# Smaller expert tiles and a reordered start of the second cross attention in a six-stage Perceiver kernel

### Which function is being tuned?

```python
# second cross attention
qh = einsum('nqhd,ed->nqhe', q, Wq); kh = einsum('nkhd,ed->nkhe', k, Wk); vh = einsum('nkhd,ed->nkhe', v, Wv)
energy = where(mask == 0, -1e20, einsum('nqhd,nkhd->nhqk', qh, kh))
attention = softmax(energy / 16, axis=3)
x = x + einsum('nhqk,nkhd->nqhd', attention, vh).reshape(N, qlen, 256) @ Wo.T + bo
...
# experts, on the normalised x of 256 tokens; w1 (1024, 8, 256), w2 (256, 8, 1024)
probs = softmax(einsum('bsd,ed->bse', x, gate_w))
topk_probs, topk_idx = top_k(probs, 2)
oh = one_hot(topk_idx, 8)
h = gelu(einsum('bsd,fed,bske->bskf', x, w1, oh) + b1[topk_idx])
y = einsum('bskf,def,bske->bskd', h, w2, oh) + b2[topk_idx]
x = x + sum(y * topk_probs[..., None], axis=-2)
```

### What was edited?

CAP becomes 112. The pick matrix stays 128 columns wide and its last CAP columns are used, so the gather product is as wide as before; the gathered tokens that are copied out of PSUM, the hidden layer's columns, the activations, the split of the hidden layer, and the weights of the output layer shrink to 112. The limit beyond which the second pass runs becomes 112 as well. In the second cross attention VectorE writes the third and fourth query remainder behind the maxima of tiles 0 and 1, and no longer one behind each.

```diff
--- before.py
+++ after.py
@@ -54,7 +54,7 @@
 TILES_D = B * H1 // 2
 SLOTS = 4
 SLOTS_C = 8
-CAP = P
+CAP = 112
 KD_AHEAD = 2
 KEYS_VECTOR = 6
 DQ_BANKS = (6, 7, 4, 5)
@@ -357,7 +357,11 @@
         flat_xnt = xnt[:, :, :, :].rearrange("p a k n -> p (a k n)")
         xg = flat_xnt[:, 0:KC * E * CAP].rearrange("p (k e n) -> p k e n", k=KC, e=E)
 
-        pick = nc.alloc_sbuf_tensor_at("sb_pick", [P, T, E, CAP], F32R, offset=at_xnt + 4 * 2048)
+        pick = nc.alloc_sbuf_tensor_at("sb_pick", [P, T, E, P], F32R, offset=at_xnt + 4 * 2048)
+        def gathered(i):
+
+            return bk(i).rearrange("p (e n) -> p e n", n=P)[:, :, P - CAP:P]
+
         place_t = nc.alloc_sbuf_tensor_at("sb_place_t", [P, E, T * P], F32R, offset=at_pt)
         yg = nc.alloc_sbuf_tensor_at("sb_yg", [P, 2, 2, C], F32R, offset=at_pt + 4 * 2048)
         xs = nc.alloc_sbuf_tensor_at("sb_xs", [P, 2, T, C], F32R, offset=at_pt + 4 * 3072)
@@ -944,7 +948,7 @@
             act.activation(gt, bk(4)[0:E, 0:256], ACT.Copy).then_inc(sem["gT_done"], 1)
             for i in range(2):
                 act.wait_ge(sem["xg_psum"], 2 * i + 1)
-                act.activation(xg[:, 0, 4 * i:4 * i + 4, :].rearrange("p e n -> p (e n)"), bk(2 * i)[:, 0:4 * CAP], ACT.Copy).then_inc(sem["xg_first"], 1)
+                act.activation(xg[:, 0, 4 * i:4 * i + 4, :], gathered(2 * i), ACT.Copy).then_inc(sem["xg_first"], 1)
 
             def y_hi(e):
 
@@ -1563,10 +1567,11 @@
                 for k in (2 * m, 2 * m + 1):
                     if k < TILES_D:
                         max_d(k)
-                    if m == 0:
-                        queries(2 + k)
                     if m:
                         ptd_evac(k - 2)
+                if m == 0:
+                    queries(2)
+                    queries(3)
                 if m >= 2 and m % 2 == 0:
                     inverse_sums(m // 2 - 1)
                 if m >= 5 and m % 2:
@@ -1668,7 +1673,7 @@
             for i in range(E // 2):
                 for e in range(2 * i, 2 * i + 2):
                     for t in range(T):
-                        ins = v.tensor_scalar(pick[:, t, e, :], ranks[:, P - CAP:P], place[:, t, e:e + 1], None, ALU.is_equal)
+                        ins = v.tensor_scalar(pick[:, t, e, :], ranks, place[:, t, e:e + 1], None, ALU.is_equal)
                 ins.then_inc(sem["pick_done"], 1)
             link(v.tensor_copy(turner[:, :, P:P + E], gates))
             v.tensor_tensor(turner[:, :, P + E:PLACES], gates, turner[:, :, P:P + E].bitcast(F32), ALU.subtract).then_inc(sem["gate_done"], 1)
@@ -1677,7 +1682,7 @@
             v.tensor_scalar(overflow, tiny[:, 44:45], float(CAP), None, ALU.is_gt).then_inc(sem["overflow"], 1)
             for i in range(2):
                 v.wait_ge(sem["xg_psum"], 2 * i + 2)
-                v.tensor_copy(xg[:, 1, 4 * i:4 * i + 4, :].rearrange("p e n -> p (e n)"), bk(2 * i + 1)[:, 0:4 * CAP]).then_inc(sem["xg_second"], 1)
+                v.tensor_copy(xg[:, 1, 4 * i:4 * i + 4, :], gathered(2 * i + 1)).then_inc(sem["xg_second"], 1)
 
             def place_evac(e):
                 v.wait_ge(sem["place_psum"], e + 1)
@@ -2356,7 +2361,7 @@
                 for c in range(KC):
                     for part in range(2):
                         for t in range(T):
-                            ins = mm(bk(2 * (i // 2) + c)[:, i % 2 * 2 * CAP:(i % 2 + 1) * 2 * CAP], xs[:, part, t, c * P:(c + 1) * P],
+                            ins = mm(bk(2 * (i // 2) + c)[:, i % 2 * 2 * P:(i % 2 + 1) * 2 * P], xs[:, part, t, c * P:(c + 1) * P],
                                      pick[:, t, 2 * i:2 * i + 2, :].rearrange("p e n -> p (e n)"),
                                      start=part == 0 and t == 0, stop=part == 1 and t == T - 1)
                     if i % 2:
@@ -2375,7 +2380,7 @@
 
                     pe.wait_ge(sem["overflow"], 1)
                 for t in range(T):
-                    ins = mm(bk(4 + e % 2)[0:CAP, t * PLACES:(t + 1) * PLACES], pick[:, t, e, :], turner[:, t, :], start=True, stop=True)
+                    ins = mm(bk(4 + e % 2)[0:CAP, t * PLACES:(t + 1) * PLACES], pick[:, t, e, P - CAP:P], turner[:, t, :], start=True, stop=True)
                 ins.then_inc(sem["place_psum"], 1)
 
             def hidden_f(e):
```

### Where does the old version spend its time?

The page is one execution under the profiler, slowest core; times in us unless marked ns, Lnnn a source line. Parts: engine busy times, 40 slices in busy tenths (PEclk is TensorE's granted clock), DMA queues, the critical chain, the costliest instruction groups (busy, mean ns, idle before and its releaser), DMA issues.

```text
span 470.1 us, 8626 instructions
## 1 busy us (share of the span) xinstructions
PE 417.6 (89%) x3368; PEld 320.7 (68%) x3368; DVE 343.3 (73%) x854; ACT 206.8 (44%) x408; POOL 89.7 (19%) x116
## 2 busy tenths in 40 slices
PE   5998999999999999637689867999997978999993
PEld 2886888888888888312443535766775555899993
DVE  5887989977867631789751268899985777868773
ACT  4636353345432101157212057878880350557560
POOL 7160098570000000000000047056001000000000
PEclk9999999999999999897889997999999998999999
DMA  7991200000000200998072299742246000058700
GB/s 254 355 270 39 91 0 2 0 1 0 2 0 1 89 1 16 382 378 297 1 268 91 63 224 337 183 133 50 91 137 223 1 2 1 0 179 294 246 0 25
DMA packets 38602, 55.61 MB, mean 118 GB/s; under 512 B 1408, under 2 KB 31632, under 8 KB 38560
## 3 DMA queue, kind: packets, MB, share of 16 engines
q1 hardware_dynamic: 38560, 55.04, 37.5%
HBM read 54.77 MB, written 0.26 MB: 117 GB/s over the span
## 4 chain that ended last, share of the span: by engine, by line
PE 71%; DVE 17%; issue 7%; ACT 3%; DMA 1%; POOL 1%; POOLq 0%; DVEq 0%; ACTq 0%
PE bank L1887 12%; PE scores L1848 9%; PE scores L2395 6%; PE bank L2241 3%; PE scores L2224 3%; PE scores L2209 3%; PE bank L2224 3%; PE scores L1870 3%; PE bank L2413 2%; PE scores L2413 2%; PE scores L1744 2%; PE scores L2135 2%; PE bank L1903 2%; PE bank L1889 1%; PE bank L1916 1%
## 5 line engine op out<-in xcount | busy, mean ns | idle before, releaser
L1532 DVE CUSTOM_DVE_ANT_0 sb_wA<-scores,sb_maskb 128x1024 f32<-128x1024 f32 x32 | 38.9, 1217 | 4.8 <-PE scores L2209 4.8
L752 ACT ACTIVATE sb_prob<-scores,sb_nmax 128x1024 f32<-128x1024 f32 x16 | 17.8, 1112 | 55.3 <-DVE sb_nmax L1156 54.9
L1744 PE MATMUL scores<-sb_identb 128*128 128x512 bf16 x123 | 35.1, 448 | 7.7 <-DVE sb_arena_o L1420 5.8
L1848 PE MATMUL scores<-sb_cols_hi,sb_qs 128*128 128x512 f32 x128 | 39.1, 407 | 1.1 <-ACT sb_prob L754 1.1
L907 ACT ACTIVATE sb_wA<-sb_wA,sb_nmax 128x1024 f32<-128x1024 f32 x32 | 36.8, 1151 | 5.1 <-DVE sb_nmax L1532 4.0
L587 POOL TENSOR_TENSOR sb_rstd<-sb_var,sb_half 128x2 f32<-128x2 f32 (+1 forms) x5 | 3.9, 774 | 170.4 <-DVE sb_var L1042 120.0
L1744 PEld LDWEIGHTS scores<-sb_identb 128*128 128x128 bf16 x123 | 13.6, 112 | 25.9 <-issue 14.8
L1887 PE MATMUL bank<-sb_pt,sb_ctx 128*128 128x256 f32 x128 | 29.0, 379 | 0.0
L1150 DVE TENSOR_REDUCE sb_mx<-scores 128x1 f32<-128x1024 f32 x16 | 19.6, 1222 | 12.7 <-PE scores L1856 12.7
L1848 PEld LDWEIGHTS scores<-sb_cols_hi,sb_qs 128*128 128x128 f32 x128 | 23.0, 189 | 6.9 <-ACT sb_prob L754 1.7
L1887 PEld LDWEIGHTS bank<-sb_pt,sb_ctx 128*128 128x128 f32 x128 | 23.7, 190 | 2.9
(11 more groups left out here) (525 smaller groups left out, 1136.9 us busy)
## 6 DMA issues: line engine op xcount, KB each, us to landing
sb_ctx<-in_ctx SPq DMA_DIRECT2D x6, 1024.0 KB, 9.3
sb_xnt<-in_ctxt SPq DMA_DIRECT2D x32, 128.0 KB, 6.3
sb_ring<-in_w1b SPq DMA_DIRECT2D x4, 1024.0 KB, 9.5
sb_ring<-in_w2b SPq DMA_DIRECT2D x4, 1024.0 KB, 11.9
sb_wA<-in_w1b SPq DMA_DIRECT2D x4, 1024.0 KB, 5.2
sb_wA<-in_w2b SPq DMA_DIRECT2D x4, 1024.0 KB, 8.1
sb_ring<-in_w2a SPq DMA_DIRECT2D x3, 1024.0 KB, 7.5
sb_ring<-in_w1a SPq DMA_DIRECT2D x2, 1024.0 KB, 7.3
```

The lines of the kernel that those rows point to most:

```text
L1532: v.tensor_tensor_reduce(smd[:, k % SCORE_BUFFERS, :], pair, maskb[:, :], -1.0 / 16.0, -MASKED * 100.0, ALU.add, ALU.min, nmax[:, k:k + 1] ...
L1744: mm(bank, identb[:, :], identb[:, :].unsqueeze(1).broadcast_to([P, 4, P]), start=True, stop=True)
L1848: mm(bk(j), qs[k % 2][:, part, c, :], columns[:, c, j * 512:(j + 1) * 512], start=n == 0, stop=n == 3 * KC - 1)
```

### How fast was the old version?

| what | value |
|---|---|
| time, median of three runs | 472.92 us (471.79 to 477.35) |
| time of the profiled execution, its span | 471.9 us, 470.1 us |
| busy TensorE, VectorE, ScalarE, GpSimd | 89%, 73%, 44%, 19% |
| mean granted TensorE clock | 0.971 |
| chain that ended last | TensorE 71%, VectorE 17%, issue 7% |
| TensorE busy from 415 to 455 us (experts) | 40.00 of 40 us |

### What did the forecast say?

It took TensorE, or what feeds it, to bound both places. About 0.8 us from the earlier second scores and perhaps 0.1 us from narrower copies made about -0.9 us from 472.4 us: 471.5 us, 8 times in 10 between 468.0 and 473.5 us.

### What happened to the run time?

Run time stayed within half a per cent, down by 0.48%.

The changed kernel takes 473.23 us (median of 20 runs, 468.41 to 477.08), the kernel before 475.58 us (median of 20 runs, 471.79 to 478.41). The ratio is 0.9952, 95% interval 0.9929 to 0.9975: half a per cent faster, some 2.3 us (1.2 to 3.4 us). The four runs of after above 1.5% over its fastest are left out of the ratio; the medians of all 20 runs give 0.9951. No record of the second expert pass appears; both profiles have 8626 instructions.

The account below looks back on a forecast made before the run.

Parts of the forecast that it names:

- The start of the cross attention: Second cross attention: with both remainders behind tile 1's maximum, second scores start 0.8 us earlier and the third maximum moves as far.
- The hidden layer: Expert stage: 128x128 float32 weights set the step, so 112 columns bring about nothing; if columns set it, 3.5 us off.
- The output layer: Expert stage: it still streams 256 columns, so the smaller capacity was given no gain there.
- the narrower copies of the gathered tokens: Ahead of the first hidden product in the expert stage: perhaps 0.1 us less.
- The clock: TensorE's pause in the second cross attention: the clock, 0.56 from 282 to 284 us, was expected to fall again; no size given.
- The second expert pass: An expert with 113 to 128 tokens triggers it: 56 to 113 us more, about 560 us; slower by over 2% 0.06.
- The level: Whole kernel before the change: its usual time was taken as 472.4 us.

### Why was the prediction right in sign and too small in size?

The measured gain is 2.3 us (1.2 to 3.4 us); the main cause that the runs show is the earlier start of the second scores in the second cross attention. With the order changed alone, TensorE's pause there fell from 3.35 to 2.59 us, the third scores came 0.8 us earlier (9.09 us after the first, not 9.89 us), and the kernel took 0.9978 of the time before (0.9944 to 1.0012; this interval holds 1, so the cause rests on the traces more than on the time; at equal clock the estimate is 1.1 us less, +- 0.8 us). With both remainder pairs put ahead of that maximum instead, the third scores came 0.79 us later than before. The shorter expert loop adds 0.66 us, read in the profile with the capacity changed alone, whose time does not resolve it (0.9977 to 1.0027). These two make 1.4 us; the other 0.9 us of the median gain has no place in the traces. It lies inside the interval, and the time of one and the same kernel moves as much from set to set: three sets of runs of the kernel before had medians of 475.58, 475.13 and 474.61 us.

- The start of the cross attention: I said that with both remainders behind the maximum of tile 1 the second scores start 0.8 us earlier and the third maximum, which waited 1.06 us for them, moves as far. Right: 0.78 us, and the wait is 0.27 us.
- The hidden layer: I said that its step is set by the 128x128 float32 weights, since 8 columns take as long as 128. Right: one expert's hidden layer takes 3.63 us with 128 columns, 3.59 us with 112, 3.60 us with 64. The 0.04 us that came off all the same were left out of the sum. The Trainium skill, page "TensorE: Matmul & The Clock Gate", section "Back-to-back issue gap", says that weight load and matmul together set the spacing of matmuls; the trace agrees in so far as the step is 0.11 us a record (3.60 us / 32) whatever the columns, with the same weights.
- The output layer: "still streams 256 columns", and therefore nothing. This is the step that failed, a term put at nothing. Its weights are the hidden layer's CAP columns, and they shrank: loads of 174 ns, not 192 ns, and 2.79 us, not 2.83 us, for 23 steps. Together with the hidden layer's 0.04 us that is some 0.08 us per expert, 0.66 us over the loop with the capacity changed alone, where I had allowed 0.1 us for the whole capacity. That 0.1 us was meant for the narrower copies of the gathered tokens; they brought some 0.04 us at most (from the first gather product to the first hidden product 4.29 and 4.30 us with 112 slots, 4.33 to 4.35 us with 128).
- The clock: I expected it to fall in the shorter pause again, and it did (0.67 from 282 to 284 us). I did not price it. With the order left as before and the pause filled by idle products, the clock stayed full there and the kernel took 0.9963 of the time before (0.9933 to 0.9992), a larger gain than the order alone gave in the medians. The change itself did not gain by it: with the new order the third scores came 9.09 to 9.12 us after the first, whether the lower clock lasted 3.4 or 6.8 us.
- The second expert pass, my way to be slower, did not occur: both profiles have 8626 instructions.
- The level: I took 472.4 us for the time before, from three runs; 20 runs gave 475.58 us. That my 471.5 us (468.0 to 473.5 us) holds 473.23 us is luck in part: two misses cancel in part, a level 3 us too low and a gain of 0.9 us where 2.3 us were measured.

### What carries over to other kernels?

Before pricing a narrower tile, ask for each product which operand becomes narrower: here streamed columns brought next to nothing where a full float32 weight block sets the step (3.60 us with 64 columns, 3.63 us with 128), and columns of the weights brought a little although 256 columns are streamed (2.79 us with 112, 2.83 us with 128). Narrower still was not better: with 64 slots a whole expert took 7.12 us, with 128 slots 7.06 us, as another product grew longer. Work that a later step needs, put ahead of the reduction that TensorE waits for, cost its full step here (0.79 us a pair); put behind, it ran beneath TensorE but for a wait of 0.26 us in one of three profiles. For changes under 1%, read the stages from mark to mark in several profiles and note the clock in each: two executions of one kernel differed here by more than the change.

### What did the runs show that I had not expected?

With only 64 slots of each expert sent through the hidden and output layers the clock fell in the middle of the expert loop, while TensorE was busy for 1.71 of the 2 us before, and stayed low though it was busy throughout (windows of that kernel: us, busy PE, PEld, DVE, ACT, POOL, clock, DMA share, GB/s):

```profile
408.00:410.00 2.00, 1.71 (x15) 1.43 (x13) 2.00 (x8) 0.63 (x2) 0.00 (x0) 1.00 0.00 0
410.00:412.00 2.00, 1.85 (x12) 1.72 (x10) 2.00 (x8) 0.31 (x1) 0.00 (x0) 0.58 0.00 0
412.00:423.00 11.00, 11.00 (x53) 11.00 (x54) 4.84 (x20) 3.13 (x10) 0.00 (x0) 0.50 0.00 1
```

53 records in 11 us, where the loop passes some 88 in 10 us at full clock: an estimate of 5 us lost. No profile with 112 or 128 slots has such a stretch between the first hidden product and the last expert's output layer. Whether the narrower products cause it stays open; it is one execution.

The executions of one kernel scatter by 6.6 us (471.79 to 478.41 us before) and the profiled ones differ in where the clock is low. From the gate product to the first hidden product it took 10.80 us where the clock stayed full (capacity 112 in the old order), 12.23 to 12.27 us in three profiles with 3.4 us at the lower clock, and 13.84 to 13.94 us in three with 6.8 us, whatever the capacity and the order. The last output layer waits 2.9 us in both profiles, until 0.1 us after VectorE has split the last weights; after that wait it ran at full clock before and at half clock after, 2.3 us apart.
